# Attention: two query chunks combined at a time on VectorE, and other places for the small TensorE work

## What was changed

`combine` handles two chunks, in banks 5 and 6, by one call: it waits for the second of the two weighted sums, does the row sums, reciprocals, factors and their sums for both in single operations, and then each of the three long steps twice, with one drain between steps. The places of the weighted sums, of the transposes (behind product 7 instead of 2) and of four scores change.

```diff
-    usm = [att.f32(8) for _ in range(2)]
+    usm = [att.f32(16) for _ in range(2)]
...
-    SC_AT = [13, 15, 18, 23, 26, 29]
+    SC_AT = [13, 15, 17, 22, 25, 28]
-    AV_AT = {0: 0, 4: 1, 16: 2, 21: 3}
+    AV_AT = {3: 0, 5: 1, 19: 2, 21: 3}
...
-            win = bass.AP(s0.tensor, s0.offset, [s0.ap[0], (130, 2), (130, 2)])
+            win = bass.AP(s0.tensor, s0.offset, [s0.ap[0], (512, 2), (130, 2), (130, 2)])
-            v.wait_ge(*at("mav", (u, p)))
-            v.reduce_sum(sm[:, 0:2], win, axis=AX.X)
+            v.wait_ge(*at("mav", (u, p + 1)))
+            v.reduce_sum(resh(sm[:, 0:4], (2, 2)), win, axis=AX.X)
             v.drain()
-            v.reciprocal(sm[:, 2:4], sm[:, 0:2])
+            v.reciprocal(sm[:, 4:8], sm[:, 0:4])
             v.drain()
-            v.tensor_tensor(sm[:, 4:6], sm[:, 2:4], a01[:, 2 * Q:2 * Q + 2], ALU.mult)
+            v.tensor_tensor(sm[:, 8:12], sm[:, 4:8], a01[:, 2 * Q:2 * Q + 4], ALU.mult)
             v.drain()
-            v.tensor_tensor(sm[:, 6:7], sm[:, 4:5], sm[:, 5:6], ALU.add)
-            r1, r2 = utm[2 * j], utm[2 * j + 1]
-            v.tensor_scalar(r1, U[:, 0:128], sm[:, 4:5], None, ALU.mult)
+            v.tensor_tensor(sm[:, 12:14], resh(sm[:, 8:12], (2, 2))[:, :, 0], resh(sm[:, 8:12], (2, 2))[:, :, 1],
+                            ALU.add)
+            for i in range(2):
+                v.tensor_scalar(utm[2 * i], bank(5 + i)[:, 0:128], sm[:, 8 + 2 * i:9 + 2 * i], None, ALU.mult)
             v.drain()
-            v.scalar_tensor_tensor(r2, U[:, 130:258], sm[:, 6:7], r1, ALU.mult, ALU.add)
+            for i in range(2):
+                v.scalar_tensor_tensor(utm[2 * i + 1], bank(5 + i)[:, 130:258], sm[:, 12 + i:13 + i], utm[2 * i],
+                                       ALU.mult, ALU.add)
             v.drain()
...
-            v.scalar_tensor_tensor(ob, U[:, 260:388], sm[:, 5:6], r2,
-                                   ALU.mult, ALU.add).then_inc(*up("comb", (u, p)))
+            for i in range(2):
+                v.scalar_tensor_tensor(obf[(u % 2) * 4 + p + i], bank(5 + i)[:, 260:388],
+                                       sm[:, 9 + 2 * i:10 + 2 * i], utm[2 * i + 1],
+                                       ALU.mult, ALU.add).then_inc(*up("comb", (u, p + i)))
...
-                for p in range(4):
-                    combine(u - 1, p)
+                combine(u - 1, 0)
+                combine(u - 1, 2)
...
-                if u >= 2 and c == 2:
+                if u >= 2 and c == 7:
                     otrans(u - 2)
```

More of the change, by code:

```diff
@@ L1143, in combine @@
         def combine(u, p):
[L1144 to L1147, removed]
-            win = bass.AP(s0.tensor, s0.offset, [s0.ap[0], (130, 2), (130, 2)])
+            sm = usm[p // 2]
+            s0 = bank(5)[:, 128:129]
+            win = bass.AP(s0.tensor, s0.offset, [s0.ap[0], (512, 2), (130, 2), (130, 2)])
             Q = (u % 2) * 4 + p
-            ob = obf[(u % 2) * 4 + p]
-            v.wait_ge(*at("mav", (u, p)))
-            v.reduce_sum(sm[:, 0:2], win, axis=AX.X)
+            v.wait_ge(*at("mav", (u, p + 1)))
+            v.reduce_sum(resh(sm[:, 0:4], (2, 2)), win, axis=AX.X)
             v.drain()
-            v.reciprocal(sm[:, 2:4], sm[:, 0:2])
+            v.reciprocal(sm[:, 4:8], sm[:, 0:4])
             v.drain()
-            v.tensor_tensor(sm[:, 4:6], sm[:, 2:4], a01[:, 2 * Q:2 * Q + 2], ALU.mult)
+            v.tensor_tensor(sm[:, 8:12], sm[:, 4:8], a01[:, 2 * Q:2 * Q + 4], ALU.mult)
             v.drain()
-            v.tensor_tensor(sm[:, 6:7], sm[:, 4:5], sm[:, 5:6], ALU.add)
-            r1, r2 = utm[2 * j], utm[2 * j + 1]
-            v.tensor_scalar(r1, U[:, 0:128], sm[:, 4:5], None, ALU.mult)
+            v.tensor_tensor(sm[:, 12:14], resh(sm[:, 8:12], (2, 2))[:, :, 0], resh(sm[:, 8:12], (2, 2))[:, :, 1],
+                            ALU.add)
+            for i in range(2):
+                v.tensor_scalar(utm[2 * i], bank(5 + i)[:, 0:128], sm[:, 8 + 2 * i:9 + 2 * i], None, ALU.mult)
             v.drain()
-            v.scalar_tensor_tensor(r2, U[:, 130:258], sm[:, 6:7], r1, ALU.mult, ALU.add)
+            for i in range(2):
+                v.scalar_tensor_tensor(utm[2 * i + 1], bank(5 + i)[:, 130:258], sm[:, 12 + i:13 + i], utm[2 * i],
+                                       ALU.mult, ALU.add)
             v.drain()
```

## The program it belongs to

```python
x = x + 0.5 * ffn(layernorm(x))          # base product 4096x4096 + low-rank experts
x = x + attn(layernorm(x))
x = x + 0.5 * ffn(layernorm(x))

def attn(x):                             # B=2, S=4096, 32 heads of 128, one K/V head
    Q = (x @ Wq.T) per head;  K = x @ Wk.T;  V = x @ Wv.T
    Qr = Q * cos + rotate_half(Q) * sin;  Kr likewise
    for i in range(0, S, 256):           # windows of 512 keys, each query lies in two
        s = sigmoid(Qr[i:i+512] @ Kr[i:i+512].T * scale)
        w = (s / s.sum(-1)) @ V[i:i+512]
        out = (1 - alpha) * out + alpha * w      # on the 256 queries that overlap
    return out @ Wo.T
```

## Baseline

| | |
|---|---|
| median of the timed runs | 2594.86 us |
| the profiled execution, its own time | 2605.93 us |
| its span (slowest of 8 cores) | 2604.4 us |
| granted TensorE clock, mean of the cores | 0.968 to 0.974 |
| PE busy | 2402.8 us, 92% |
| DVE (VectorE) busy | 986.5 us, 38% |
| ACT (ScalarE) busy | 946.4 us, 36% |
| chain that ended last | PE 59%, DVE 16%, DVEq 9%, DMA 6% |
| products of the queries, L1465 PE MATMUL | x2048, mean 380 ns |
| from 1100 to 1200 us: PE / DVE / ACT / POOL busy | 95.43 / 84.08 / 55.57 / 11.39 us, clock 1.00 |

### One profiled run, no edit

One profiled execution on the slowest core, in us unless ns is written; L12 is line 12 of the kernel. 1 busy time (PEld: TensorE's weight loads), 2 busy tenths in 40 slices (PEclk: granted clock), 3 DMA queues, 4 the chain that ended last, 5 costly groups with the idle time before them and its releaser, 6 DMA issues.

```text
span 2604.4 us, 38955 instructions; the slowest of 8 cores (2585.8 to 2604.4 us)
## 1 busy us (share of the span) xinstructions
PE 2402.8 (92%) x12994; PEld 1166.3 (45%) x12994; DVE 986.5 (38%) x2581; ACT 946.4 (36%) x1066; POOL 613.6 (24%) x602
## 2 busy tenths in 40 slices
PE   3568999999999569999999999999999898999999
PEld 2444444444444224455445454444444344444444
DVE  5561111111113348888888888401010052222222
ACT  3432322222222215555555555443333232322221
POOL 0021544444442211111111111344444221000000
PEclk8789999999999779999999999999999999999999
DMA  6943655555575853333333333577777885766763
GB/s 213 291 139 117 224 174 173 176 174 171 170 238 172 264 162 98 98 98 99 103 101 103 100 98 98 186 270 254 227 232 232 265 287 165 248 225 212 227 222 111
DMA packets 115762, 469.90 MB, mean 180 GB/s; under 512 B 13680, under 2 KB 13936, under 8 KB 78192
## 3 DMA queue, kind: packets, MB, share of 16 engines
q1 hardware_dynamic: 97648, 408.69, 51.0%
q0 software_dynamic: 17920, 58.73, 5.7%
HBM read 408.65 MB, written 58.72 MB: 179 GB/s over the span
## 4 chain that ended last, share of the span: by engine, by line
PE 59%; DVE 16%; DVEq 9%; DMA 6%; issue 6%; ACT 2%; SPq 1%; POOL 0%; ACTq 0%; POOLq 0%
PE PS L1302 54%; DVEq L1153 5%; DVE arena L1156 3%; DVE arena L1162 3%; DVEq L1161 2%; DVE arena L1084 2%; DVE arena L1154 2%; DVE arena L1158 2%; PE PS L1274 1%; PE PS L1314 1%; DMA arena<-wo 1%; DMA arena<-wb 1%; DMA arena<-x1h 1%; ACT arena L722 1%; ACT arena L706 1%
## 5 line engine op out<-in xcount | busy, mean ns | idle before, releaser
L1302 PE MATMUL PS<-arena 128*128 128x512 bf16 x7104 | 1571.6, 381 | 10.8 <-DVE arena L1018 2.8
L1302 PEld LDWEIGHTS PS<-arena 128*128 128x128 bf16 x7104 | 696.6, 98 | 854.8 <-issue 26.3
L706 ACT ACTIVATE arena<-arena 128x2048 bf16<-128x2048 f32 (+1 forms) x268 | 449.1, 1697 | 495.3 <-PE PS L1302 232.4
L1465 PE MATMUL PS<-arena 128*128 128x512 bf16 x2048 | 555.9, 380 | 0.0
L858 ACT ACTIVATE arena<-PS 128x512 bf16<-128x512 f32 x384 | 228.9, 597 | 298.2 <-PE PS L1484 294.7
L749 ACT ACTIVATE arena<-arena 128x512 f32<-128x512 f32 x145 | 90.5, 628 | 601.9 <-DVE arena L1012 400.6
L1012 DVE SCALAR_TENSOR_TENSOR arena<-PS,arena 128x512 f32<-128x512 f32 x96 | 71.9, 750 | 554.5 <-PE PS L1314 547.1
L1465 PEld LDWEIGHTS PS<-arena 128*128 128x128 bf16 x2048 | 187.9, 98 | 141.6 <-issue 2.8
L650 POOL TENSOR_TENSOR arena<-arena 128x512 bf16<-128x512 f32 x64 | 80.9, 1264 | 611.4 <-DVE arena L1086 611.4
L606 POOL TENSOR_TENSOR arena<-arena 128x512 f32<-128x512 f32 x145 | 184.2, 1270 | 56.6 <-ACT arena L749 56.5
L1010 DVE TENSOR_TENSOR arena<-PS,arena 128x512 f32<-128x512 f32 x64 | 44.2, 691 | 384.4 <-PE PS L1302 368.9
(11 more groups left out here) (118 smaller groups left out, 1351.0 us busy)
## 6 DMA issues: line engine op xcount, KB each, us to landing
arena<-wb SPq DMA_DIRECT2D x128, 1024.0 KB, 7.9
arena<-wq SPq DMA_DIRECT2D x64, 1024.0 KB, 6.3
arena<-wo SPq DMA_DIRECT2D x64, 1024.0 KB, 7.3
arena<-xp SPq DMA_DIRECT2D x24, 1024.0 KB, 12.4
arena<-xr SPq DMA_DIRECT2D x96, 256.0 KB, 2.8
x1h<-arena POOLq DMA_DIRECT2D x96, 256.0 KB, 3.6
arena<-x1h SPq DMA_DIRECT2D x48, 512.0 KB, 8.9
arena<-x1h SPq DMA_DIRECT2D x64, 256.0 KB, 2.9
```

What stands on the lines that cost most here:

```text
L706: a.activation(dst[:, 16 - n:16, :], src[:, 16 - n:16, :], ACT.Copy).then_inc(*up("cast", m))
L1302: mm = pe.matmul(b, w[:, c, :], xct[:, c, :], start=(c == 0), stop=(stop and c == NC - 1))
L1465: mm = pe.matmul(bank(u % 2), w[:, c, :], xc[hf][:, c, :], start=(c == 0), stop=(c == NC - 1))
```

## Measured

New time over old: 0.9856, so faster.

The changed kernel takes 2559.87 us (median of 4 runs, 2558.23 to 2563.98) beside 2596.88 us for the kernel before; the ratio is 0.9856, 95% interval 0.9835 to 0.9878, or 37 us less. In some executions of a kernel the cores of one die show a lower granted clock (0.82 to 0.94 in these runs, beside 0.97) and take longer; all comparisons are of executions without that.

What follows compares the result with a forecast made beforehand. VectorE bound an attention unit at 10.57 us; after merging, a loop through both pairs would, at about 10.1. About 0.45 us saved on some 63 units is 28 us, giving 2567 us, range 2551 to 2584.

Steps and rivals of the forecast that it cites:

- VectorE sets the unit before: Attention before the change: VectorE sets the 10.57 us of a unit; TensorE has less to do, about 9.8 us.
- a loop binds: Attention after the change: second pair waits for the fourth weighted sum, which waits for the first pair; about 10.1 us.
- The path over GpSimd's addition: Attention: the way over GpSimd's addition (1.26 us) to the first score takes nearly as long as about 10.1 us.
- the forecast's estimate of TensorE's work: Attention, one unit: 32 products, scores worth six, 24 short weighted-sum matmuls and four transposes, about 9.8 us.
- the long operations of a pair: Attention, VectorE combining two chunks: six long operations take about 2.25 us, after 0.77 of tiny ones; 3.0 together.
- The other side: Attention: pairing exposes about 0.6 us more in the loop; unit 10.7 us, kernel about 2603 us; slower by over 0.3%: 0.05.

## Looking back

### Why the prediction was right

The main cause: before, VectorE went without a wait for another engine through all of the 10.57 us of a unit (one head, half of a core's queries), drains included, and TensorE, with 9.8 us of work, waited for it. Doing the tiny operations for two query chunks (a pair) at once takes VectorE's work in a unit down to about 8.7 us (rotation 2.12, first pair 3.66 with one operation stretched beside GpSimd, second pair 2.88 up to the next rotation). The new places of the small TensorE work then let the unit fall to 10.04 us, close to TensorE's own 9.82. Neither half does it alone. With the new places alone the kernel took 1.0003 times the time before (interval 0.9992 to 1.0013), with the merging alone 1.0043 (1.0026 to 1.0059), with both 0.9856 (0.9835 to 0.9878).

*VectorE sets the unit before.* This step held: moving the small TensorE work without merging took away the wait of a unit's first weighted sum for the last sigmoid, and the unit stayed at 10.57 us, VectorE never waiting for TensorE.

*After it, a loop binds: first pair, third weighted sum, two products, fourth, second pair, rotation, about 10.1 us.* The loop is real, and it kept the forecast from crediting all of VectorE's saving. With the third weighted sum put back three products earlier, and nothing else changed, two products between it and the fourth became five products and a score, and the unit went from 10.04 to 10.80 us; the kernel took 1.0041 times the time before (1.0025 to 1.0057). With that one place new and the other old places kept, the unit was 10.34 us; there the first weighted sum waits 0.35 us for the last sigmoid. But in the changed kernel itself this loop is not quite what holds TensorE up: from 1000 to 1600 us TensorE shows no wait for VectorE's combinations, and the third weighted sum has about 0.1 us to spare (an estimate from its rows).

*The path over GpSimd's addition comes to nearly the same.* It did, and by a little it is the longer one: TensorE's one stop in a unit, 0.22 us, lies in front of the first score, behind that addition. With GpSimd adding half of the columns the unit fell to 9.82 us, and TensorE stops nowhere in it; the forecast's estimate of TensorE's work, counted by columns, was 9.8. That run also shortens the small operation in the first pair, so no run takes one path away without the other.

*The term that was mis-sized* is the long operations of a pair. The sum took 2.25 us for six, up to the next instruction; they took 2.07 (1413.33 to 1415.40). Two of one kind that do not depend on each other last 0.60 together, where a single one takes 0.34. The second pair therefore lasts 2.88 us up to the rotation and not 3.0, and as it lies in both paths the unit came to 10.04 instead of 10.12: about 5 of the 9 us between the 28 forecast and the 37 measured. The rest is outside the typical unit. By the trace, 63 units took 671.7 us before, 5.5 more than 63 times 10.575, and 634.1 after, 1.6 more than 63 times 10.04: of the 37.6 us saved there, about 34 come from the unit and 4 from fewer odd, longer ones, which the forecast did not count. That odd delays on VectorE lengthen a unit only where it has no slack fits this, but was only argued.

*The other side*, 0.6 us more in the loop and a unit of 10.7, is a real neighbour: with the merging and the old places it was 10.81 us. What brought it was the places, that of one weighted sum above all, and not a longer stretch of the tiny operations: the stretched one took 0.97 us in the changed kernel and 0.65 us with the old places.

### What to carry to other kernels

When an engine that sets the time is relieved, look for the loop of waits that runs through it and the next engine, and add up one turn of it: the gain ends there or at the other engine's own work, whichever is longer. Merging two steps delays the first one's result and starts the second later, so what stands between them in the other engine's queue is paid almost in full (here 0.76 of 0.86 us, the difference being the slack of that path); move the consumers close together. When neither half of a change is worth anything alone, test all four combinations before throwing one away.

### What the runs showed of the hardware

A multiplication of 4 elements a partition on VectorE took 0.16 us alone and 0.97 us beside GpSimd's addition, and ended with it: the addition ran from 1417.70 to 1418.96, the small operation from 1418.02 to 1418.99. A reciprocal of 4 elements, which has one input, took 0.18 us at 1417.76, inside the same addition. With the addition cut to 0.72 us (1403.64 to 1404.36) the same operation took 0.42 us and ended at 1404.37. With the merging and the old places it starts later in the addition (1409.82, the addition running from 1409.19 to 1410.46), took 0.65 us and ended at 1410.47. The Trainium skill, "GPSIMD Engine Reference", section "1. Specifications", says that GpSimd's SBUF interfaces are shared with VectorE and names instructions with two SBUF inputs as contending; this one has two, and the trace agrees.

Two independent scalings on VectorE with no drain between them took 0.60 us, where one takes 0.34; the three steps of the rotation, which start at different partitions, follow each other at 0.70 us for 0.69 of work, with no overlap. The Trainium skill, "VectorE: DVE Perf Modes", section "Two Vector instructions with no wait between them", has a model in which an instruction starts before the earlier one has ended unless an input or the output begins in another quadrant of partitions than that of the instructions ahead; both numbers agree with it.
